# A graph attention layer and an eight-head attention layer: one ring of four PSUM banks, and the mask's part of the logits taken off TensorE

## The edit

`pj` has four banks in one ring, and `o_ps` is gone: the heads' outputs take banks of the ring (PV0, PV1), one for each row tile with all eight heads. ZT on TensorE becomes two f32 transposes that spread s_i over the partitions; ScalarE adds s_j and applies the leaky slope in PSUM, and VectorE adds the transposed mask and takes the maximum. The mask is made on GpSimd and transposed by DMA. The scores of two pairs of heads are made one right after the other. The f16 parts of s_i go, two small VectorE operations of the layernorm become reductions, and the scaling of the inverse sum moves to ScalarE. The orders of all five engines' bodies are new; that of TensorE is shown (runs of removed lines left out), the others follow the same lags: layer 0 starts one pass earlier.

```diff
-PJ_ORDER = (("AT0", 3), ("AT1", 3), ("V0", 4), ("K1", 4), ("S", 2), ("WH0", 2), ("WH1", 2), ("V1", 4), ("ZT", 2),
-            ("Q0", 3), ("K0", 3), ("Q1", 3), ("WO0", 5), ("WO1", 5))
-PASSES_BEHIND = 5
+BANKS = 4
+PJ_ORDER = (("Q0", 3), ("K0", 3), ("AT0", 2), ("WO0", 5), ("WO1", 5), ("AT1", 2), ("Q1", 3), ("S", 1), ("K1", 3),
+            ("OB", 3), ("PV0", 4), ("ZT", 1), ("PV1", 4), ("WH0", 1), ("V0", 3), ("V1", 3), ("WH1", 1))
+PASSES_BEHIND = 6
...
         def bank(step, g):
-            return USES[step, g] % 2
+            return USES[step, g] % BANKS
...
+            def transpose_mask(g):
+                sp.wait_ge(mask_done, g + 1)
+                if g:
+                    need_evicted(sp, "ZT", g - 1)
+                sp.dma_start_transpose(maskt[:].rearrange("p r t q -> p (r t) q"),
+                                       mask[g % 4][:].rearrange("p r n -> p (r n)")).then_inc(maskt_landed, 16)
...
+            def mask_of(g):
+                pool.wait_ge(adj_loaded, 16 * (g + 1))
+                need(pool, masked_done, 8 * (g - 3))
+                need(pool, maskt_landed, 16 * (g - 3))
+                pool.tensor_scalar(mask[g % 4][:], adj_in[:], 0.0, MASKED, ALU.is_le, ALU.mult).then_inc(mask_done, 1)
...
-            def z_logits(g):
-                pe.wait_ge(mask_done, g + 1)
-                pe.wait_ge(s_lo_done, g + 1)
+            def spread_terms(g):
+                need_evicted(pe, "S", g)
                 if g == 0:
-                    pe.wait_ge(ident_ready, 2)
+                    pe.wait_ge(ident_ready, 1)
                 dst = take_pj("ZT", g)
...
+                for r in range(RT):
+                    last = pe.transpose(dst[:, r * P:(r + 1) * P], s_terms[:, r, 0:1].to_broadcast([P, P]), id32[:])
                 last.then_inc(pj_ready, 1)
...
-            def scores(g, u):
-                k = 4 * g + u
-                need_evicted(pe, f"Q{u // 2}", g)
-                need_evicted(pe, f"K{u // 2}", g)
-                need(pe, masked_done, 2 * (k - 1))
+            def scores(g, half):
+                need_evicted(pe, f"Q{half}", g)
+                need_evicted(pe, f"K{half}", g)
+                need(pe, masked_done, 2 * (4 * g + 2 * half))
                 qh, ql, kh, kl = q_hi[g % 2], q_lo[g % 2], k_hi[g % 2], k_lo[g % 2]
...
+                for u in (2 * half, 2 * half + 1):
+                    for r in range(RT):
+                        for n, (qq, kk) in enumerate(((qh, kh), (qh, kl), (ql, kh))):
+                            for j in range(2):
+                                h = slice(DH * j, DH * (j + 1))
+                                last = pe.matmul(lg[:, u % 2, j, r * N:(r + 1) * N], qq[h, u, r * P:(r + 1) * P], kk[h, u, :],
+                                                 start=(n == 0), stop=(n == 2))
+                    last.then_inc(lg_ready, 1)
+            def probs_times_v(g, r):
+                for u in range(NH // 2):
+                    pe.wait_ge(pt_landed[u], 16 * (g + 1))
+                for jt in range(RT):
+                    need_evicted(pe, f"V{jt}", g)
+                dst = take_pj(f"PV{r}", g)
                 vh, vl = v_hi[g % 2], v_lo[g % 2]
...
+                for u in range(NH // 2):
+                    for j in range(2):
+                        h = slice((2 * u + j) * DH, (2 * u + j + 1) * DH)
+                        last = split_product(dst[:, h], [(pt[:, u, 0, 2 * j + r, jt, :], pt[:, u, 1, 2 * j + r, jt, :],
+                                                          vh[:, jt, h], vl[:, jt, h]) for jt in range(RT)])
+                last.then_inc(pj_ready, 1)
...
             def body(i):
...
                 if live(i - 3):
                     project_qk(i - 3, "q", 0)
                     project_qk(i - 3, "k", 0)
+                if live(i - 2):
+                    mix_rows(i - 2, 0)
+                if live(i - 5):
+                    project_o(i - 5, 0)
+                if live(i - 3):
+                    scores(i - 3, 0)
+                if live(i - 5):
+                    project_o(i - 5, 1)
+                if live(i - 2):
+                    mix_rows(i - 2, 1)
+                if live(i - 3):
                     project_qk(i - 3, "q", 1)
+                if live(i - 1):
+                    attention_terms(i - 1)
+                if live(i - 3):
+                    project_qk(i - 3, "k", 1)
+                if i == 3:
+                    sum_out_bias()
                 if live(i - 4):
                     probs_times_v(i - 4, 0)
-                if live(i - 3):
-                    scores(i - 3, 0)
-                if live(i - 5):
-                    project_o(i - 5, 0)
-                    project_o(i - 5, 1)
+                if live(i - 1):
+                    spread_terms(i - 1)
+                if live(i - 4):
+                    probs_times_v(i - 4, 1)
+                if live(i - 1):
+                    project_wh(i - 1, 0)
                 if live(i - 3):
                     scores(i - 3, 1)
+                    project_v(i - 3, 0)
+                    project_v(i - 3, 1)
+                if live(i - 1):
+                    project_wh(i - 1, 1)
...
             def z_leaky(g):
-                act.wait_ge(s_hi_done, 2 * (g + 1))
-                need(act, z_exp_done, g)
                 z = product("ZT", g)
-                for jt in range(RT):
-                    last = act.activation(z_e[:, jt, :], z[:, jt * N:(jt + 1) * N], ACT.Prelu, bias=sj_bias[:, jt:jt + 1],
-                                          scale=1 / WS, alpha=LEAK)
-                last.then_inc(pj_free[bank("ZT", g)], 1)
+                for jt, cols in ((1, slice(N, 2 * N)), (0, slice(0, N))):
+                    last = act.activation(z[:, cols], z[:, 0:N], ACT.Prelu, bias=s_terms[:, jt, 1:2], alpha=LEAK)
+                last.then_inc(z_leaky_done, 1)
             def z_exp(g):
-                act.wait_ge(z_max_done, g + 1)
+                need_evicted(act, "ZT", g)
                 need(act, p0_lo_done, g)
                 for jt in range(RT):
-                    last = act.activation(p0[:, jt, :], z_e[:, jt, :], ACT.Exp, bias=z_negmax[:, jt:jt + 1],
+                    last = act.activation(p0[:, jt, :], z_neg[:, jt, :], ACT.Exp, bias=z_negmax[:, jt:jt + 1], scale=-1.0,
                                           accum_out=z_sum[:, jt:jt + 1])
                 last.then_inc(z_exp_done, 1)
...
             def s_sums(g):
                 need_product(dve, "S", g)
-                need(dve, s_hi_done, 2 * g)
+                need_product(dve, "ZT", g - 1)
+                need(dve, z_leaky_done, g)
                 dve.tensor_reduce(s_terms[:], pj[:, bank("S", g), 0:4 * RT].rearrange("p (r part s) -> p r s part", part=2, s=2),
                                   AX_X, ALU.add).then_inc(pj_free[bank("S", g)], 1)
...
             def z_max(g):
-                need_evicted(dve, "ZT", g)
-                dve.tensor_reduce(z_negmax[:], z_e[:], AX_X, ALU.max, negate=True).then_inc(z_max_done, 1)
+                dve.wait_ge(z_leaky_done, g + 1)
+                dve.wait_ge(maskt_landed, 16 * (g + 1))
+                need(dve, z_exp_done, g)
+                carry_waits(6)
+                z = pj[:, bank("ZT", g), :].rearrange("p (t r q) -> p t r q", t=RT, r=RT)
+                for jt in range(RT):
+                    last = dve.tensor_tensor_reduce(out=z_neg[:, jt, :].rearrange("p (r q) -> p r q", r=RT), in0=z[:, jt],
+                                                    in1=maskt[:, :, jt, :], scale=-1 / WS, scalar=-NO_SCORE, op0=ALU.add,
+                                                    op1=ALU.min, accum_out=z_negmax[:, jt:jt + 1])
+                last.then_inc(pj_free[bank("ZT", g)], 1)
```

More of the change, by code:

```diff
@@ L33, in pj_uses @@
         for step, lag in PJ_ORDER:
-            if 0 <= i - lag < graphs:
+            if 0 <= i - lag < graphs and (step != "OB" or i == lag):
                 uses[step, i - lag] = len(uses)
@@ L93, in build @@
         stats = [sb(f"stats{i}", [P, RT, 6], F32) for i in range(2)]
-        moments = [sb(f"moments{i}", [P, RT, 2], F32) for i in range(2)]
+        moments = [sb(f"moments{i}", [P, RT, 3], F32) for i in range(2)]
         neg_mean = [sb(f"neg_mean{i}", [P, RT], F32) for i in range(2)]
@@ L177, in build @@
         pj_ready = sem("pj_ready")
-        pj_free = [sem(f"pj_free{i}") for i in range(2)]
+        pj_free = [sem(f"pj_free{i}") for i in range(BANKS)]
         wh_hi_done = sem("wh_hi_done")
-        s_hi_done = sem("s_hi_done")
-        s_lo_done = sem("s_lo_done")
-        z_max_done = sem("z_max_done")
+        maskt_landed = sem("maskt_landed")
+        z_leaky_done = sem("z_leaky_done")
         z_exp_done = sem("z_exp_done")
@@ L258, in transpose_p @@
                 sp.wait_ge(p_lo_done, k + 1)
-                need(sp, pv_done, k - 3)
+                need_product(sp, "PV0", g - 1)
+                need_product(sp, "PV1", g - 1)
                 if g == 0:
@@ L305, in body @@
```

(252 more changed lines are left out.)

140 lines of the change are left out of this document (29 added, 111 removed).

## What the kernel has to compute

```python
h = maximum(layernorm(x), 0)                       # layer 0: one head, graph attention
Wh = h @ W;  s_i = Wh @ a1;  s_j = Wh @ a2
e = leaky(s_i[:, :, None] + s_j[:, None, :])       # leaky slope 0.2
e = where(adj > 0, e, -9e15)
x = x + leaky(softmax(e, axis=1) @ Wh)             # softmax over i
h = maximum(layernorm(x), 0)                       # layer 1: eight heads of 64
q, k, v = h @ Wq + bq, h @ Wk + bk, h @ Wv + bv
p = softmax(where(adj > 0, q_h @ k_h.T / 8, -1e9))
x = x + relu(concat(p @ v_h) @ Wo + bo)
```

## The kernel as it stood

| | |
|---|---|
| time, median of 3 (lowest to highest) | 2395.09 us (2394.74 to 2397.05) |
| profiled execution: its own time, its span | 2400.54 us, 2398.7 us |
| mean granted TensorE clock | 0.988 of full speed |
| TensorE busy (products / weight loads) | 2324.4 us, 97% / 1504.0 us, 63% |
| VectorE, ScalarE, GpSimd busy | 1461.8 us, 61%; 1563.6 us, 65%; 1545.1 us, 64% |
| DMA queue's share of 16 engines' span | 68.7% |
| chain of waits, share of TensorE | 95% |

### Profiler output for the unedited kernel

How to read it: one execution, slowest core, us unless ns; L and a number is a source line. 1 busy time by engine, 2 the same in 40 slices (tenths; PEclk the granted TensorE clock), 3 DMA queues, 4 the chain that set the end, 5 groups by cost and what they waited for, 6 DMA issues and landing times.

```text
span 2398.7 us, 61691 instructions
## 1 busy us (share of the span) xinstructions
PE 2324.4 (97%) x22540; PEld 1504.0 (63%) x22540; DVE 1461.8 (61%) x5083; ACT 1563.6 (65%) x4104; POOL 1545.1 (64%) x1161
## 2 busy tenths in 40 slices
PE   3999999999999999999999999999999999999996
PEld 1666666666666666666666666666666666666663
DVE  4566666566666666666666656666666666666653
ACT  3666666666676676676676676676676676676662
POOL 3566666676676676676666666666666666666652
PEclk8999999999999999999999999999999999999998
DMA  5477677766776776777767776777676767776754
GB/s 153 99 137 143 140 133 144 142 136 140 143 135 140 138 140 141 136 143 142 131 147 141 130 149 142 129 149 143 129 148 138 135 145 141 134 142 141 138 119 88
DMA packets 988875, 328.81 MB, mean 137 GB/s; under 512 B 936608, under 2 KB 952992, under 8 KB 988576
## 3 DMA queue, kind: packets, MB, share of 16 engines
q1 hardware_dynamic: 988576, 324.87, 68.7%
HBM read 56.37 MB, written 33.55 MB: 37 GB/s over the span
## 4 chain that ended last, share of the span: by engine, by line
PE 95%; POOL 1%; DMA 1%; issue 1%; ACT 1%; DVE 1%; SPq 1%; POOLq 0%; ACTq 0%; DVEq 0%
PE pj L418 26%; PE pj L419 25%; PE pj L420 25%; PE lg L507 8%; PE o_ps L418 3%; PE o_ps L420 2%; PE o_ps L419 2%; PE pj L461 1%; PE pj L463 1%; PE pj L462 1%; PE pj L447 1%; PE pj L449 0%; POOL rstd L324 0%; POOL p_parts L358 0%; SPq L284 0%
## 5 line engine op out<-in xcount | busy, mean ns | idle before, releaser
L358 POOL TENSOR_TENSOR p_parts<-p_exp,p_parts 128x1024 f16<-128x1024 f32 x256 | 545.9, 2133 | 288.6 <-ACT p_parts L675 288.6
L666 ACT ACTIVATE p_exp<-scores_neg,negmax 128x256 f32<-128x256 f32 x1024 | 507.6, 500 | 2.7 <-DVE negmax L836 2.0
L836 DVE CUSTOM_DVE_ANT_0 scores_neg<-lg,mask 128x256 f32<-128x256 f32 x1024 | 382.1, 419 | 0.0
L637 ACT ACTIVATE mixed<-pj 128x512 f32<-128x512 f32 x128 | 75.3, 588 | 395.0 <-PE pj L420 395.0
L353 POOL TENSOR_TENSOR x<-mixed,x_in 128x512 f32<-128x512 f32 x128 | 162.4, 1270 | 247.3 <-ACT mixed L637 247.3
L418 PE MATMUL pj<-h1t,w_hi_q 128*128 128x256 f16 x1024 | 280.0, 273 | 12.6 <-DMA h1t<-h_parts 3.7
L420 PE MATMUL pj<-h1t,w_lo_q 128*128 128x256 f16 x1024 | 280.2, 274 | 0.0
L419 PE MATMUL pj<-h1t,w_hi_q 128*128 128x256 f16 x1024 | 280.2, 274 | 0.0
L338 POOL TENSOR_TENSOR h_parts<-hn,h_parts 128x1024 f16<-128x1024 f32 x128 | 272.7, 2130 | 10.3
L418 PE MATMUL pj<-h1t,w_hi_k 128*128 128x256 f16 x1024 | 279.3, 273 | 0.0
L419 PE MATMUL pj<-h1t,w_hi_k 128*128 128x256 f16 x1024 | 279.2, 273 | 0.0
(11 more groups left out here) (122 smaller groups left out, 6720.6 us busy)
## 6 DMA issues: line engine op xcount, KB each, us to landing
x_in<-in_x_dram SPq DMA_DIRECT2D x64, 512.0 KB, 4.2
out_dram<-y_out SPq DMA_DIRECT2D x64, 512.0 KB, 5.3
adj_in<-in_adj_dram SPq DMA_DIRECT2D x64, 256.0 KB, 4.6
pt<-p_parts SPq DMA_TRANSPOSE x256, 4.5
p_exp<-in_L_gnn_W_dram SPq DMA_DIRECT2D x1, 1024.0 KB, 6.5
scores_neg<-in_L_gnn_Wq_dram SPq DMA_DIRECT2D x1, 1024.0 KB, 10.6
h0t<-h_parts SPq DMA_TRANSPOSE x64, 4.3
h1t<-in_L_gnn_Wk_dram SPq DMA_DIRECT2D x1, 1024.0 KB, 6.6
```

The lines of the kernel that those rows point to most:

```text
L358: pool.tensor_tensor(p_parts[k % 2][:, 1, :], p_exp[:, k % 2, :, :].rearrange("p j n -> p (j n)"), p_parts[k % 2][:, 0, :], ALU.subtract). ...
L666: last = act.activation(p_exp[:, k % 2, s, :], scores_neg[:, k % 2, s, :], ACT.Exp, bias=negmax[:, k % 2, s:s + 1], scale=-1.0, accum_out= ...
L836: last = dve.tensor_tensor_reduce(out=scores_neg[:, k % 2, s, :], in0=lg[:, k % 2, j, r * N:(r + 1) * N], in1=mask[g % 4][:, r, :], scale= ...
```

## On the chip

The edit saved 2.6% of the run time.

| | before | after |
|---|---|---|
| time, median (lowest to highest) | 2395.04 us (2394.74 to 2397.05) | 2333.01 us (2332.00 to 2333.74), four runs each |
| ratio after / before, 95% interval | | 0.9739 (0.9722 to 0.9756) |
| profiled execution: its own time, its span | | 2332.00 us, 2330.2 us |
| mean granted TensorE clock | | 0.994 |
| TensorE busy (products / weight loads) | | 2260.7 us, 97% / 1479.7 us, 64% |

What follows compares the result with a forecast made beforehand. The prediction took TensorE's in-order instruction stream to set a graph's period. Its terms gave 0.6 to 1.0 us a graph; 0.75 was taken, times 64 graphs, 48 us off 2395: 2347 us, range 2322 to 2400.

Steps and rivals of the forecast that it cites:

- TensorE's in-order stream sets the period: Middle of the run: TensorE busy 199.20 of 200 us, no other engine reaching 140, so only its stream's changes count.
- The logits of layer 0 (ZT), two transposes for twelve products: TensorE's stream: twelve products taking 0.67 us leave, two f32 transposes of 0.11 to 0.42 come; net 0.25 to 0.56.
- Merging four groups of scores into two: TensorE's scores: each edge into or out of a group costs 0.09 to 0.10 us; two groups fewer save 0.38.
- Four banks in the ring: PSUM ring: four banks let evictions lag further, perhaps 0.1 us a graph.
- The sum: All terms on TensorE together: 0.6 to 1.0 us a graph, 0.75 taken, times 64 graphs: 48 us off 2395.
- The start and the end as they are: Ends of the run: left unchanged; the last graph waits for all four pairs of heads, a few us at most.
- The other engines have room: GpSimd takes the mask, VectorE a doubled z maximum, DMA 64 transposes; all have room by busy share.
- The way to the other side: Transposes wait for a sum queued on VectorE; 1.1 us late each graph gives about 2417 us; slower 0.17.

## Review

### Why the prediction was right, and which of its terms were too small

The prediction gave 2347 us, 2322 to 2400, and faster with a chance of 0.78; the kernel takes 2333.01 us where it took 2395.04. The range reached past the kernel before, so it held the case of no gain too; what the prediction had right is that the gain comes from a shorter stream of instructions on TensorE. **The main cause is that a pass of TensorE, which was idle for 0.8 of 200 us before and for none of them after, became 1.02 us shorter: 0.42 by two transposes in place of twelve products, 0.40 by two groups of scores less, 0.20 by a wait for a PSUM bank that is gone.** By the means of the profiled runs (36.14 and 35.10 us), 60 full passes make 62.0 us, the whole difference.

- *TensorE's in-order stream sets the period.* It held for the changed kernel: TensorE is busy for 200.00 of 200 us, making the two transposes twice lengthened a pass by 0.22 us, about what the second pair takes, and moving the mask back from GpSimd to VectorE left the time at 2334.11 us. Of the kernel before, busy for 199.20, it was not the whole truth: each pass also held the wait of 0.20 us for a PSUM bank, which the prediction did not see.
- *The logits of layer 0 (ZT), two transposes for twelve products: 0.25 to 0.56 us a graph.* It came to 0.42, and the pair of f32 transposes to 0.25 us, inside the bounds that were read from f16 products. This is read from the two timelines; the twelve products were not put back into the new order.
- *Merging four groups of scores into two: 0.38 us.* It came to about 0.40 in the timelines, and with the four places put back alone the kernel took 2359.67 us and a pass 35.53 in place of 35.10. The change between products of 128 rows and scores of 64 rows costs about 0.10 us in and 0.09 out. The Trainium skill says in "TensorEngine Tiling (Array Packing)", section Key Properties, that changing the tiling mode drains TensorE. The trace agrees that each change costs, with these 0.10 and 0.09 us; no run took the drain by itself.
- *Four banks in the ring: perhaps 0.1 us a graph.* This is the term that was mis-sized, in two ways; no row stood behind the 0.1. The wait that the banks take away was 0.20 us: in a ring of two, the first Q product (Q0) waited until ScalarE and VectorE had read out the bank of the second V product (V1), two places ahead of it. And the prediction added the terms as though each stood alone: with ZT cut to four products in the kernel before (without the mask and the low part of s_i), on two banks, the time stayed (0.9994, from 0.9985 to 1.0004), as Q0 waited just so much longer. So in the old order the 0.42 of ZT could only come in together with the banks, and those came from giving the heads' outputs places in the ring instead of two banks of their own. That the change brings both, so that the terms could be added after all, was luck and not the prediction's reasoning. With three banks, the new order took 2417.81 us, 0.8% above the kernel before, and with two 3310.82. No run gave four banks to the old order, so their worth there is read from the timelines. The Trainium skill says in "Perfetto Trace Analysis", section Matmuls, that independent groups of matmuls should rotate through different PSUM banks so that reading one out overlaps the next group. The trace agrees, and it shows how many this order needs: the same instructions take 2333, 2418 and 3311 us with four, three and two banks.
- *The sum: 0.6 to 1.0 us, of which 0.75 was taken.* The terms as given add up to 0.73 to 1.04, with 0.88 in the middle, and the taken number was below it without a reason from the rows. With 0.88 the forecast would have been 2339 us.
- *The start and the end as they are, a few us at most.* The sum came out about even, but not because nothing moved: the first rstd now stands on GpSimd behind the first mask, which waits for its DMA until 13.02 us, TensorE starts 8 us later, and by its first output projection 2.1 us of that are left.
- *The other engines have room.* They did: in the same 200 us GpSimd, with the mask, went from 135 to 148, VectorE fell from 125 to 118, and the DMA share from 0.71 to 0.69.
- *The way to the other side, transposes that wait for the sum of the attention terms (s_terms).* It did not come about. Among the waits of TensorE after the change, s_terms appears twice, 14.1 us in all, both in the ramp, and for none of the 62 other graphs:

```profile
PE pj L470 <- DVE s_terms L787: 14.1, 2, 10.7
```

### What to carry to other kernels

When an engine is busy without a gap, its instructions' starts, summed by step over one pass, give the gain of a change to a few hundredths of a microsecond; count the edges between kinds of instruction too. Before adding up terms, ask for each whether a wait for a buffer stands right behind it: a step that is shortened ahead of such a wait gives nothing until the buffer comes free earlier, and the buffer may be worth more than the step. How many buffers a ring needs is set by the readers' place in their own engine's order as well as by how long they read.

### What the runs showed of the hardware

- An f32 transpose of 128 columns in a stream costs 0.105 us (four of them take 0.46 us and two 0.25), about twice the 0.056 of an f16 product of 128 columns. The trace draws each 292 ns long on average. The Trainium skill has for a 128x128 bf16 transpose, in "TensorE: Matmul & The Clock Gate", section Part 4: PE-mode transpose, about 390 ns alone and about 275 in one kernel; the 292 ns here are near the second, and what a busy stream pays is the spacing.
- The mask of 128x512 int32 takes 1.93 us on GpSimd. On VectorE it took 1.44 us on average in the kernel before (0.43 to 1.68), and 0.42 in every graph when it was moved back in the new order. In the kernel before it starts while GpSimd is at work, as in the lines below; moved back, a mask at 1217.88 us falls into an idle time of GpSimd (1216.94 to 1219.52). No run shows by itself that the overlap is the cause.

```profile
1203.49 2.13 POOL L338 TENSOR_TENSOR h_parts<-hn,h_parts 128x1024 f16<-128x1024 f32 x1
...
1204.43 1.47 DVE L769 TENSOR_SCALAR mask<-adj_in 128x512 bf16<-128x512 int32 x1
```

- With a ring of two PSUM banks, where TensorE was busy only 156 of 200 us, its mean granted clock was 0.94 of full in that stretch, and 1.00 in the same stretch of all other kernels here. Part of the 3311 us is this lower clock; how much was not separated.
